# An eight-core conditioned transformer block on Trainium2: values of two units in one 512-column product, and ada rows in four column tiles

## The chip, the cores and the metric

The kernel runs on all 8 cores of one Trainium2 chip, two batches to a core, with no exchange between cores. The metric is device time in microseconds of the slowest core. A measurement is the median of several runs; a profiled execution on the slowest core gives the times of single instructions. The engines are TensorE (PE, with PEld for its weight loads), VectorE (DVE), ScalarE (ACT), GpSimd (POOL) and SyncE (SP, which issues DMAs).

## The reference

Two residual layers act on x of 16 batches, 128 rows and 256 columns. The first is a small masked attention of 8 heads. The second is the one that the change touches:

```python
ada = cond @ ada_w + ada_b
shift1, scale1, gate1, shift2, scale2, gate2 = split(ada, 6)
x1 = ln(x) * (1 + scale1) + shift1
q, k, v = heads(x1 @ qkv_w + qkv_b)          # 16 heads of 128
attn = softmax(q @ k.T * DH ** -0.5)
x = x + gate1 * (concat(attn @ v) @ out_w + out_b)
x2 = ln(x) * (1 + scale2) + shift2
x = x + gate2 * (gelu(x2 @ ffn_w1 + ffn_b1) @ ffn_w2 + ffn_b2)
```

## The kernel before

**Work and order.** Every engine's program is written out by hand, and the engines meet at counting semaphores: an instruction waits until a counter has reached a number. An engine runs its own instructions strictly in the order written; so does each DMA queue. There are no planners.

**Units and pieces.** The 16 heads are 8 units of two heads. A unit's weights come as one DMA of 1 MB into one of four raw slots (SP, L304 to L315); unit 8 is the second MLP matrix, unit 9 the first. A unit has four pieces of 128x512: Q (part 0), K (1), V (2) and the output projection (3). A piece that a fast product uses is split: a cast gives the high part (`high`, ScalarE for even pieces, L798, VectorE for odd ones, L929), and GpSimd subtracts it from the raw piece for the low part (`low`, L335, two operands in SBUF). Each product then is three fp32r products: high times high, low times high, high times low. Units 0 and 1 are projected for Q and K in plain fp32 from the raw pieces; their V is split by GpSimd early on.

**Slots.** High and low parts of Q, K and V lie in a ring of two units (w_hi, w_lo): the piece of unit u+2 takes the place of unit u's. `landed` (L263) makes the cast wait for the products that read the old piece:

```python
eng.wait_ge((pe_q, pe_k, pe_v)[part], unit - RING + 1)
```

pe_v counts finished value products, one to a unit (from unit 2 on), and V's eviction on VectorE counts dve_v.

**Attention steps.** There are 8 steps. Step j scores four (unit, batch, head) groups: batch 0 of unit j+1 and batch 1 of unit j-1 (`parts`, L103). TensorE's loop over j (L705) does, for j from 2 on: values of unit j+1 for both batches (`values`, L622, two accumulations of six 256-column products), weighted values of step j-1 (`weigh_values`, L654), queries and keys of unit j+2 (`project`, L613), the turn of the probabilities of step j (`turn_probs`, L645), the output projection of step j-1 (`result`, L666) and the scores of step j+1 (`attend`, L633). Steps 0, 1, 5 and the two of the tail (L738 on) differ in detail: step 0 does the values of unit 2 around the scores of step 1, step 1 does none, step 5 does batch 0 of unit 7, and batch 1 of unit 7 follows in the tail.

**Softmax.** For step j VectorE takes the maxima (`largest`, L1087), ScalarE the exponentials with their sums (`exponents`, L870, four instructions), VectorE the reciprocals and the multiplication (`normal_probs`, L1092; both operands in SBUF; it counts dve_p, and the page calls its tile V). TensorE turns the probabilities and VectorE copies them back (`turned`, L1105). The weighted values are cast to o_hi by ScalarE (`outputs`, L877), and VectorE subtracts for o_lo (`outputs`, L1099, the page's q_hi at L1102), which `result` waits for. VectorE's loop (L1122) has this order: maxima, casts, multiplication, V's eviction (`values`, L1074), o_lo, keys (`keys`, L1053), turned copy. ScalarE's loop (L891) has exponentials, o_hi, queries, two casts.

**Front.** After the first attention TensorE computes the ada rows (`ada_rows`, L483): 32 copied rows of the condition against three column tiles of 512 ada columns, turns them (L495) and spreads the gates (L503). VectorE adds the biases and makes the scales (`modulations`, L979). `first_values` (L603) computes the values of units 0 and 1. GpSimd's `residual(b)` (L342) prepares the first residual after the low parts of units 3 and 4.

## Time and profile before

| what | us |
|---|---|
| median of 3 runs (116.3 to 117.21) | 116.5 |
| the profiled execution | 116.38 |
| span of its slowest core (core 7), first to last instruction | 114.6 |
| spans of all cores | 113.6 to 114.6 |
| TensorE busy | 107.5 |
| VectorE busy | 83.3 |
| ScalarE busy | 57.7 |
| GpSimd busy | 54.7 |

The profile lists, for each engine, instructions with start and duration from the span's start; several equal ones in a row are merged into one row with their number. The chain of waits follows the work that ended last back to what released each step of it. A TensorE row's duration includes the time to fill and empty the array, so in a stream of products the distance from start to start is the cost. A plain fp32 product appears as two records.

### The profile page before, as it was taken

To read this page: it belongs to the slowest core of one execution; us is meant where nothing else is said; L and a number is where in the kernel's file an instruction comes from. 1 tells how busy PE (TensorE), PEld (TensorE's weight loads), DVE (VectorE), ACT (ScalarE), POOL (GpSimd) and SP (SyncE) were. 2 spreads that over 40 slices of the span, in tenths; PEclk is the share of its full clock that TensorE was granted. 3 is DMA by queue.
4 is the path that set the end of the run, shared out by engine and by line. 5 is a ranking of instruction groups with operands and counts; after the bars stand their busy time and mean duration, and the time that the engine had idled before them with its cause. 6 is when DMAs were issued, how large, how long until landed. Compare 5 with 4: busy or idle time off the path is not lost.

```text
span 114.6 us, 2396 instructions; the slowest of 8 cores (113.6 to 114.6 us)
## 1 busy us (share of the span) xinstructions
PE 107.5 (94%) x904; PEld 95.8 (84%) x904; DVE 83.3 (73%) x179; ACT 57.7 (50%) x166; POOL 54.7 (48%) x57
## 2 busy tenths in 40 slices
PE   7979999999999999979999999999999999799990
PEld 3557566556999999969999999999999987799980
DVE  3387865885778996597994967949866877873672
ACT  4305764657544942850762644626715752582710
POOL 3001317400039588999949369198191130289200
PEclk9999999999999999999999999999999999999998
DMA  2699999996000059999380081000000000000002
GB/s 77 125 307 279 343 320 362 395 286 247 9 0 3 0 137 366 312 297 320 80 309 20 0 306 66 0 0 0 0 6 0 0 0 0 6 6 3 0 0 92
DMA packets 2734, 14.54 MB, mean 127 GB/s; under 512 B 289, under 2 KB 1057, under 8 KB 1314
## 3 DMA queue, kind: packets, MB, share of 16 engines
q1 hardware_dynamic: 2578, 14.25, 38.2%
q10 hardware_dynamic: 144, 0.14, 0.5%
q8 instruction: 7, 0.11, 0.4%
q14 instruction: 5, 0.04, 0.1%
HBM read 14.12 MB, written 0.26 MB: 126 GB/s over the span
## 4 chain that ended last, share of the span: by engine, by line
PE 70%; DVE 13%; DMA 9%; ACT 3%; issue 1%; POOL 1%; SPq 0%; DVEq 0%; ACTq 0%
PE bank L289 30%; DMA raw<-in_weights 7%; PE bank L763 6%; PE bank L641 6%; PE bank L661 5%; PE bank L426 4%; PE bank L453 4%; PE bank L599 3%; DVE mx L953 3%; PE bank L438 3%; DMA X<-in_x 2%; PE bank L651 2%; PE bank L412 2%; PE bank L489 1%; ACT V L873 1%
## 5 line engine op out<-in xcount | busy, mean ns | idle before, releaser
L339 POOL TENSOR_TENSOR w_lo<-raw,w_hi 128x512 fp32r<-128x512 f32 x21 | 26.5, 1289 | 22.5 <-DVE xn L1230 11.9
L873 ACT ACTIVATE V<-bank,nm 128x128 f32<-128x128 f32 x32 | 11.3, 367 | 20.7 <-DVE nm L1089 20.7
L339 POOL TENSOR_TENSOR last_lo<-raw,last_hi 128x512 fp32r<-128x512 f32 x9 | 12.2, 1360 | 6.4 <-DVE V L1097 4.9
L289 PE MATMUL bank<-mod_hi,w_hi 128*128 128x256 f32 x48 | 13.9, 290 | 0.0
L289 PE MATMUL bank<-mod_hi,w_lo 128*128 128x256 f32 x48 | 13.5, 281 | 0.0
L289 PE MATMUL bank<-mod_lo,w_hi 128*128 128x256 f32 x48 | 13.5, 280 | 0.0
L829 ACT ACTIVATE pt<-bank 128x512 f32<-128x512 f32 x16 | 8.5, 599 | 8.0 <-PE bank L438 7.9
L953 DVE TENSOR_REDUCE mx<-bank 128x2 fp32r<-128x512 f32 x16 | 10.0, 683 | 3.3 <-PE bank L426 3.3
L289 PE MATMUL bank<-last_hi,q_hi 128*128 128x256 f32 x56 | 11.1, 295 | 0.8 <-DVE q_hi L1102 0.8
L866 ACT ACTIVATE Q<-bank,qb_s 128x256 f32<-128x256 f32 (+1 forms) x20 | 7.3, 436 | 6.6 <-PE bank L289 5.2
L1089 DVE TENSOR_REDUCE nm<-bank 128x4 f32<-128x512 f32 x8 | 5.5, 690 | 6.4 <-PE bank L641 6.3
L289 PE MATMUL bank<-w_hi,mod_hi 128*128 128x256 f32 x32 | 9.9, 309 | 0.0
L289 PEld LDWEIGHTS bank<-last_hi,q_hi 128*128 128x128 f32 x56 | 8.5, 189 | 1.3 <-DVE q_hi L1102 1.3
L289 PEld LDWEIGHTS bank<-mod_hi,w_lo 128*128 128x128 f32 x48 | 9.1, 189 | 0.0
L289 PEld LDWEIGHTS bank<-mod_hi,w_hi 128*128 128x128 f32 x48 | 9.0, 188 | 0.0
L289 PEld LDWEIGHTS bank<-mod_lo,w_hi 128*128 128x128 f32 x48 | 9.0, 188 | 0.0
L289 PE MATMUL bank<-w_hi,mod_lo 128*128 128x256 f32 x32 | 8.9, 280 | 0.0
L289 PE MATMUL bank<-w_lo,mod_hi 128*128 128x256 f32 x32 | 8.9, 279 | 0.0
L661 PE MATMUL bank<-mask,V 128*128 128x128 f32 x64 | 8.5, 276 | 0.1
L804 ACT CAST w_hi<-raw 128x512 fp32r<-128x512 f32 x15 | 8.5, 626 | 0.0
L641 PE MATMUL bank<-K,Q 128*128 128x128 f32 x64 | 8.5, 276 | 0.0
L763 PE MATMUL bank<-xm,raw 128*128 128x128 f32 x64 | 7.5, 276 | 0.7 <-ACT xm L811 0.7
(141 smaller groups left out, 276.4 us busy)
## 6 DMA issues: line engine op xcount, KB each, us to landing
raw<-in_weights SPq DMA_DIRECT2D x10, 1024.0 KB, 10.2
adaw<-in_ada_w SPq DMA_DIRECT2D x1, 1536.0 KB, 10.0
row<-in_rows SPq DMA_DIRECT2D x1, 1536.0 KB, 22.2
X<-in_x SPq DMA_DIRECT2D x2, 128.0 KB, 3.0
out<-ctxT SPq DMA_DIRECT2D x2, 128.0 KB, 1.7
fst<-in_first ACTq DMA_DIRECT2D x1, 132.0 KB, 2.2
sml<-in_small SPq DMA_DIRECT2D x1, 90.0 KB, 9.9
mrow<-in_cond SPq DMA_DIRECT2D x1, 2.0 KB
```

What stands on the lines that cost most here:

```text
L289: last = nc.tensor.matmul(bank, l(k), r(k), start=(start and i == 0), stop=(stop and i == len(terms) - 1))
L339: pool.tensor_tensor(low_of(unit, c0, PIECE), raw_piece(p), high_of(unit, c0, PIECE).bitcast(F32), ALU.subtract).then_inc(pool_lo, 1)
L426: last = nc.tensor.matmul(ring[(4 * n + h) % RING0][:, kt * DIM:(kt + 1) * DIM], k_rows[r, n, kt * P:(kt + 1) * P], q_rows[r, n, 0:DIM], s ...
L641: last = nc.tensor.matmul(score_bank(j)[:, i * T:(i + 1) * T], Q[:, u % KEPT, i % UH, b, :], K[:, u % KEPT, i % UH, b, :], start=True, sto ...
L661: last = nc.tensor.matmul(out_bank(j)[:, i * T:(i + 1) * T], V[:, u % KEPT, b, i % UH * DH:(i % UH + 1) * DH], pT[:, i, :], start=(i == 0 ...
L763: last = nc.tensor.matmul(Hb[n % len(Hb)][:, c % 2 * T:(c % 2 + 1) * T], raw_of(W1_UNIT, k * MLP + c * P, P), mod[:, k, one[b]], start=(k ...
L804: nc.scalar.copy(high_of(unit, c0, PIECE), raw_piece(p)).then_inc(act_hi, 1)
L829: nc.scalar.activation(pt[:, n % 2, h // 2, h % 2, :], ring[i % RING0][:, :], ACT.Exp, scale=DK ** -0.5).then_inc(act_exp, 1)
L866: last = nc.scalar.activation(dst, Qb[:, i * n:(i + 1) * n], ACT.Identity, bias=qb_s[:, h:h + 1], scale=SC)
L873: last = nc.scalar.activation(probs[:, j % 2, i, :], score_bank(j)[:, i * T:(i + 1) * T], ACT.Exp, bias=nm[:, j % 2, i:i + 1], accum_out=s ...
L953: dve.tensor_reduce(mx[:, i % RING0, :], ring[i % RING0][:, :].rearrange("p (k q) -> p k q", k=2), AX_X, ALU.max, negate=True).then_inc(dv ...
L1089: dve.tensor_reduce(nm[:, j % 2, :], score_bank(j)[:, :].rearrange("p (i k) -> p i k", k=T), AX_X, ALU.max, negate=True).then_inc(dve_mx, 1)
```

## The change

Values are computed for two units at a time, one batch at a time: for units u and u+1 (u even) the six products of 512 columns for batch 0 come after the keys of the odd step u-1, and those for batch 1 at the start of the even step u (for the last pair, in the tail). pe_v and dve_v then count batches of pairs. The V slots of both units of a pair become free only when batch 1 has been computed, so the cast of a V piece waits for a larger count (`landed`). weigh_values waits for the pair's batch. VectorE evicts a pair's batch in one operation: in even steps before o_lo, in odd steps after the keys. ScalarE's very last V cast (unit 8's third piece) moves from step 5 to behind the exponentials of step 7. `first_values` does the same for units 0 and 1, split around `turn_rows`. The ada rows become four column tiles of 384 columns, three turns instead of four, and three VectorE operations instead of six short ones. GpSimd's residual(b) additionally waits for normal_probs(b+1).

```diff
-ADA_BLOCKS = 3
-ADA_ROWS = ADA_BLOCKS * HP
+ADA_BLOCKS = 4
+ADA_COLS = 6 * DIM // ADA_BLOCKS
+ADA_TURNS = ADA_COLS // P
...
             if part < 3 and unit >= WHOLE + RING:
 
-                eng.wait_ge((pe_q, pe_k, pe_v)[part], unit - RING + 1)
+                used = unit - RING
+                eng.wait_ge((pe_q, pe_k, pe_v)[part], used + 1 if part < 2 else used - used % RING + NB)
...
                     pool.wait_ge(dve_gate, 1)
                     pool.wait_ge(pe_oT, GROUPS)
+                    pool.wait_ge(dve_p, b + 2)
                     pool.tensor_tensor(res1[:, b, :], gate[:, b, 0:DIM], row[:, OUT_B:OUT_B + DIM],
                                        ALU.mult).then_inc(pool_r1, 1)
...
                     for k in range(KT):
                         for c in range(ADA_BLOCKS):
-                            last = nc.tensor.matmul(Ab[c * HP:(c + 1) * HP, :],
+                            last = nc.tensor.matmul(Ab[c * HP:(c + 1) * HP, 0:ADA_COLS],
                                                     cond_w[:, k, :],
-                                                    adaw[:, k, c * 2 * DIM:(c + 1) * 2 * DIM], start=(k == 0),
+                                                    adaw[:, k, c * ADA_COLS:(c + 1) * ADA_COLS], start=(k == 0),
                                                     stop=(k == KT - 1))
...
+                    for q in range(ADA_TURNS):
+                        last = nc.tensor.transpose(Abt[:, q * P:(q + 1) * P], ada_s[:, q * P:(q + 1) * P], ident)
...
-                def first_values(b, u):
-
-                    pe.wait_ge(pool_v, 2 * (u + 1))
+                def first_values(b, ks):
+
+                    pe.wait_ge(pool_v, 2 * WHOLE)
                     pe.wait_ge(dve_m, b + 1)
 
-                    def v(of):
-                        return lambda k: first_v(of, u, k * UH * DH, UH * DH)
-                    return products(Vb[:, u * UH * DH:(u + 1) * UH * DH], lambda k: mod_hi[:, k, one[b]],
-                                    lambda k: mod_lo[:, k, one[b]], v(high_of), v(low_of), True, True, range(KT))
+                    def v(of, k):
+                        return of(FIRST_V, 0, WHOLE * PIECE).rearrange("p (u k d) -> p u k d", u=WHOLE, k=KT)[:, :, k, :]
+                    out = Vb[:, :].rearrange("p (u d) -> p u d", u=WHOLE)
+                    for k in ks:
+                        for l, of in ((mod_hi, high_of), (mod_lo, high_of), (mod_hi, low_of)):
+                            last = nc.tensor.matmul(out, l[:, k, one[b]], v(of, k), start=(k == 0 and l is mod_hi and of is high_of),
+                                                    stop=(k == KT - 1 and of is low_of))
+                    return last
...
-                def values(u, batches=range(NB)):
-
-                    pe.wait_ge(pool_lo, low_done(PIECES * u + 2))
-                    for i in batches:
-                        t = one[i]
-                        last = products(Vb[:, i * UH * DH:(i + 1) * UH * DH],
-                                        lambda k: mod_hi[:, k, t], lambda k: mod_lo[:, k, t],
-                                        weight(high_of, u, 2 * PIECE, UH * DH), weight(low_of, u, 2 * PIECE, UH * DH),
-                                        True, True, range(KT))
-                    return last
+                def values(u, b):
+
+                    pe.wait_ge(pool_lo, low_done(PIECES * (u + 1) + 2))
+                    pe.wait_ge(dve_v, u + b)
+                    out = Vb[:, :].rearrange("p (u d) -> p u d", u=RING)
+                    for k in range(KT):
+                        c0 = 2 * PIECE + k * UH * DH
+                        for l, w in ((mod_hi, w_hi), (mod_lo, w_hi), (mod_hi, w_lo)):
+                            last = nc.tensor.matmul(out, l[:, k, one[b]], w[:, :, c0:c0 + UH * DH],
+                                                    start=(k == 0 and l is mod_hi and w is w_hi),
+                                                    stop=(k == KT - 1 and w is w_lo))
+                    last.then_inc(pe_v, 1)
...
-                            pe.wait_ge(dve_v, b + 1 if u < 2 else u + 2 if (u, b) == (UNITS - 1, 1) else u + 1)
+                            pe.wait_ge(dve_v, u - u % RING + b + 1)
...
-                pe.wait_ge(dve_ada, 4)
+                pe.wait_ge(dve_ada, 2)
                 project_whole(Kb, 1, 0).then_inc(pe_k, 1)
-                first_values(0, 0)
+                first_values(0, (0,))
                 turn_rows(0, 1)
-                first_values(0, 1).then_inc(pe_v, 1)
+                first_values(0, (1,)).then_inc(pe_v, 1)
                 attend(0)
...
                 pe.wait_ge(dve_v, 1)
-                first_values(1, 0)
-                first_values(1, 1).then_inc(pe_v, 1)
+                first_values(1, range(KT)).then_inc(pe_v, 1)
...
                 for j in range(STEPS - 2):
                     u = j + 2
-                    if j >= 2:
-                        pe.wait_ge(dve_v, u - 1)
-                        values(u - 1).then_inc(pe_v, 1)
+                    if j and j % 2 == 0:
+                        values(j, 1)
                     if j:
                         weigh_values(j - 1)
                     pe.wait_ge(act_q, u)
                     project(Qb, 0, u).then_inc(pe_q, 1)
                     pe.wait_ge(dve_k, u)
                     project(Kb, 1, u).then_inc(pe_k, 1)
+                    if j % 2:
+                        values(j + 1, 0)
                     turn_probs(j)
                     if j == STEPS - 3:
-                        pe.wait_ge(dve_v, UNITS - 1)
-                        values(UNITS - 1, (0,)).then_inc(pe_v, 1)
                         attend(j + 1)
                         result(j - 1)
                     elif j:
                         result(j - 1)
                         attend(j + 1)
                     else:
-                        pe.wait_ge(dve_v, u)
-                        values(u, (0,))
                         attend(j + 1)
-                        values(u, (1,)).then_inc(pe_v, 1)
 
                 j = STEPS - 1
                 ahead, behind = (0, 1), (2, 3)
                 weigh_values(j - 2)
                 attend(j)
-                pe.wait_ge(dve_v, UNITS)
-                values(UNITS - 1, (1,)).then_inc(pe_v, 1)
+                values(UNITS - RING, 1)
...
-                    act.wait_ge(dve_ada, 5 if use else 2)
+                    act.wait_ge(dve_ada, 3)
...
-                nc.scalar.copy(ada_s[:, :], Ab[0:ADA_ROWS, :]).then_inc(act_ada, 1)
+                nc.scalar.copy(ada_s[:, :], Ab[:, 0:ADA_COLS]).then_inc(act_ada, 1)
...
@@ -893,10 +895,11 @@
                         exponents(j)
                         outputs(j - 1)
                     queries((j + 2,), None)
-                    high(2)
+                    high(2 if j < STEPS - 3 else 1)
                 exponents(STEPS - 2)
                 outputs(STEPS - 3)
                 exponents(STEPS - 1)
+                high(1)
                 outputs(STEPS - 2)
...
+                    turned = Abt[:, 0:ADA_COLS].rearrange("p (q h e b r) -> p h e q b r", q=ADA_TURNS, h=2, e=2, b=NB)
+                    by_half = ada[:, :, :].rearrange("p (h m) b -> p h m b", h=2)
+                    bias = sml[:, S_ADAB:S_ADAB + 8].rearrange("p (h m) -> p h m", h=2)
+                    dve.tensor_tensor(by_half[:, :, 0:3, :], turned[:, :, 0, :, :, 0],
+                                      bias[:, :, 0:3, None].to_broadcast([P, 2, 3, NB]), ALU.add).then_inc(dve_ada, 1)
+                    dve.tensor_tensor(by_half[:, :, 3, :], turned[:, :, 1, 0, :, 0],
+                                      bias[:, :, 3, None].to_broadcast([P, 2, NB]), ALU.add).then_inc(dve_ada, 1)
+                    dve.wait_ge(dve_ada, 2)
+                    dve.tensor_scalar(by_half[:, :, 2:4, :], by_half[:, :, 2:4, :], 1.0, RSTD_SCALE, ALU.add,
+                                      ALU.mult).then_inc(dve_ada, 1)
                     contexts(3)
-                    add_bias(SHIFT2, 2, 2, 1)
-                    add_bias(SCALE2, 2, 0, 2)
-                    dve.wait_ge(dve_ada, 4)
-                    make_scale(SCALE2)
...
+                def values(u, b):
+
+                    dve.wait_ge(pe_v, u + b + 1)
+                    h0, u0 = u * UH * DH, u % KEPT
+                    dve.tensor_tensor(V[:, u0:u0 + RING, b, :], Vb[:, :].rearrange("p (u d) -> p u d", u=RING),
+                                      row[:, V_B + h0:V_B + h0 + RING * UH * DH].rearrange("p (u d) -> p u d", u=RING),
+                                      ALU.add).then_inc(dve_v, 1)
...
@@ -1123,21 +1106,23 @@
                     largest(j)
                     high(1 if j == 1 else 2)
                     normal_probs(j)
-                    values((j + 1,), None)
+                    if j % 2 == 0:
+                        values(j, 1)
                     outputs(j - 1)
                     if j == 1:
                         high(1)
                     keys((j + 2,), None)
+                    if j % 2:
+                        values(j + 1, 0)
                     turned(j)
                 j = STEPS - 1
-                last_values(0)
...
                 outputs(j - 2, slice(2 * T, 4 * T))
-                last_values(1)
+                values(UNITS - RING, 1)
                 normal_probs(j)
                 outputs(j - 1)
```

On TensorE, around step 3 of the kernel before (bank1 takes values, bank6 weighted values, bank4 queries; two thirds of the value products and most of the query products are not shown):

```order
L641 MATMUL bank7<-K,Q 128x128
L289 MATMUL bank1<-w_hi,mod_hi 128x256 [waits pool_lo,dve_v]
L289 MATMUL bank1<-w_hi,mod_lo 128x256
L289 MATMUL bank1<-w_lo,mod_hi 128x256
...
L661 MATMUL bank6<-mask,V 128x128 [waits dve_v,dve_pt]
...
L289 MATMUL bank4<-mod_hi,w_hi 128x256 [waits pool_lo,act_q]
```

The same engine around step 3 of the changed kernel (bank0 takes keys, bank5 the turned probabilities):

```order
L649 MATMUL bank7<-K,Q 128x128
L669 MATMUL bank6<-mask,V 128x128 [waits dve_v,dve_pt]
...
L291 MATMUL bank0<-mod_lo,w_hi 128x256
L636 MATMUL bank1<-w_hi,mod_hi 128x512 [waits dve_v,pool_lo]
L636 MATMUL bank1<-w_hi,mod_lo 128x512
L636 MATMUL bank1<-w_lo,mod_hi 128x512
...
L659 MATMUL bank5<-fst,V0 128x128 [waits dve_p]
```

The values of step 3 have moved from ahead of the weighted values to between the keys and the turn; in step 4 they stand ahead of the weighted values again.

On ScalarE of the changed kernel, from the end of step 3 into step 4 (the first cast is Q's piece of unit 6, the second V's):

```order
L868 ACTIVATE Q<-bank,qb_s 128x256 [waits pe_q]
L868 ACTIVATE Q<-bank,qb_s 128x256
L806 CAST w_hi<-raw 128x512 [waits pe_q,l_raw2]
L806 CAST w_hi<-raw 128x512 [waits pe_v,l_raw2]
L875 ACTIVATE V,sums<-bank,nm 128x128 [waits dve_mx]
```

The same place in the kernel before:

```order
L866 ACTIVATE Q<-bank,qb_s 128x256 [waits pe_q]
L866 ACTIVATE Q<-bank,qb_s 128x256
L804 CAST w_hi<-raw 128x512 [waits pe_q,l_raw2]
L804 CAST w_hi<-raw 128x512 [waits pe_v,l_raw2]
L873 ACTIVATE V,sums<-bank,nm 128x128 [waits dve_mx]
```

Nothing has moved here; the count of pe_v that the second cast waits for has. For unit 6 it was reached by the values of unit 4 at the start of step 3; now it is reached by batch 1 of units 4 and 5 at the start of step 4.

## Rows read from the trace of the kernel before

**Rows 1.** The page's first part, TensorE's line.

```profile
PE 107.5 (94%) x904; PEld 95.8 (84%) x904; DVE 83.3 (73%) x179; ACT 57.7 (50%) x166; POOL 54.7 (48%) x57
```

**Rows 2.** Chain of waits by time, step 3: start us, us, what.

```profile
61.68 1.41 PE bank L289 x12
63.08 0.89 PE bank L661 x8
63.98 2.84 PE bank L289 x24
66.82 0.44 PE bank L651 x4
67.25 1.41 PE bank L289 x12
```

**Rows 3.** Chain of waits by time, step 1 into step 2.

```profile
39.59 7.78 DMA raw<-in_weights
...
47.39 1.27 DVE w_hi L935
...
48.78 1.03 DVE V L1097
...
50.41 0.61 DVE q_hi L1102
...
51.06 1.69 PE bank L289 x12
52.75 1.04 PE bank L641 x8
```

**Rows 4.** Timeline of TensorE, ada rows: start us, us, instruction.

```profile
23.75 1.49 PE L489 MATMUL bank<-adaw,cond_w 128*32 128x512 f32 x9
...
25.06 0.61 PE L489 MATMUL bank<-adaw,cond_w 128*32 128x512 f32 x3
```

**Rows 5.** Chain of waits by time, the context projection of batch 1.

```profile
29.79 0.43 PE bank L481 x2
```

**Rows 6.** Timelines of TensorE and VectorE, step 0; TensorE, result(2).

```profile
43.10 0.60 PE L651 MATMUL bank<-fst,V 128*128 128x128 f32 x4
...
43.30 0.69 DVE L1065 TENSOR_TENSOR K<-bank,sml 128x512 f32<-128x512 f32 x1 [0.16 <-PE bank L289]
...
67.01 0.48 PE L289 MATMUL bank<-last_hi,q_hi 128*128 128x256 f32 x2
```

**Rows 7.** Timelines of ScalarE, GpSimd and VectorE around the softmax.

```profile
58.27 1.15 ACT L804 CAST w_hi<-raw 128x512 fp32r<-128x512 f32 x2
58.97 3.77 POOL L339 TENSOR_TENSOR w_lo<-raw,w_hi 128x512 fp32r<-128x512 f32 x3 [1.67 <-ACT w_hi L804]
62.44 0.37 ACT L873 ACTIVATE V<-bank,nm 128x128 f32<-128x128 f32 x1 [3.03 <-DVE nm L1089]
...
65.16 0.68 DVE L1085 TENSOR_TENSOR V<-bank,row 128x512 f32<-128x512 f32 x1
65.76 0.68 DVE L1102 TENSOR_TENSOR q_hi<-bank,q_hi 128x512 fp32r<-128x512 f32 x1
...
85.38 0.37 ACT L873 ACTIVATE V<-bank,nm 128x128 f32<-128x128 f32 x1 [2.32 <-DVE nm L1089]
...
87.13 0.69 DVE L1097 TENSOR_TENSOR V<-V,rinv 128x512 f32<-128x512 f32 x1
```

**Rows 8.** Timelines of GpSimd and VectorE where they run side by side.

```profile
38.28 1.28 POOL L339 TENSOR_TENSOR last_lo<-raw,last_hi 128x512 fp32r<-128x512 f32 x1 [1.20 <-ACT last_hi L804]
38.41 1.70 DVE L1097 TENSOR_TENSOR V<-V,rinv 128x512 f32<-128x512 f32 x1
...
48.34 0.92 POOL L346 TENSOR_TENSOR oT<-gate,row 128x256 f32<-128x256 f32 x1
```

**Rows 9.** Chain of waits by time, tail.

```profile
86.92 0.89 PE bank L641 x8
...
92.31 0.99 PE bank L289 x6
```

More of the change, by code:

```diff
@@ L156, in build @@
         cond_w = sb("cond_w", [P, KT, HP])
[L157 removed]
+        ada_s = sb("ada_s", [P, ADA_COLS])
         ada = sb("ada", [P, 8, NB])
@@ L497, in turn_ada @@
                     pe.wait_ge(act_ada, 1)
-                    for q in range(4):
-                        last = nc.tensor.transpose(Abt[:, q * ADA_ROWS:(q + 1) * ADA_ROWS], ada_s[:, q * P:(q + 1) * P],
-                                                   ident[0:ADA_ROWS, 0:ADA_ROWS])
+                    for q in range(ADA_TURNS):
+                        last = nc.tensor.transpose(Abt[:, q * P:(q + 1) * P], ada_s[:, q * P:(q + 1) * P], ident)
                     last.then_inc(pe_adaT, 1)
@@ L510, in spread_gates @@
                                                     ident[r0:r0 + HP, at:at + 1].to_broadcast([HP, P]),
-                                                    ada_s[r0:r0 + HP, g * DIM:(g + 1) * DIM], start=True, stop=True)
+                                                    ada_s[r0:r0 + HP, P:P + DIM], start=True, stop=True)
                     last.then_inc(pe_gate, 1)
@@ L1065, in keys @@
                     dve.tensor_tensor(dst, src, bias, ALU.add).then_inc(dve_k, 1)
-                def last_values(b):
-                    dve.wait_ge(pe_v, UNITS + b)
-                    at = V_B + (UNITS - 1) * UH * DH
-                    dve.tensor_tensor(V[:, (UNITS - 1) % KEPT, b, :], Vb[:, b * UH * DH:(b + 1) * UH * DH],
-                                      row[:, at:at + UH * DH], ALU.add).then_inc(dve_v, 1)
-                def values(units, b):
-                    dve.wait_ge(pe_v, b + 1 if b is not None else units[0] + 1)
-                    h0, u0, n = units[0] * UH * DH, units[0] % KEPT, len(units)
-                    src = Vb[:, :].rearrange("p (i d) -> p i d", i=2)
-                    if b is None:
-                        dst = V[:, u0, :, :]
-                        bias = row[:, None, V_B + h0:V_B + h0 + UH * DH].to_broadcast([P, NB, UH * DH])
-                    else:
-                        dst = V[:, u0:u0 + n, b, :]
-                        bias = row[:, V_B + h0:V_B + h0 + n * UH * DH].rearrange("p (u d) -> p u d", u=n)
-                    dve.tensor_tensor(dst, src, bias, ALU.add).then_inc(dve_v, 1)
+                def values(u, b):
[4 more added lines that the diff above has]
+                                      ALU.add).then_inc(dve_v, 1)
                 def largest(j):
@@ L1110, in _ @@
                 dve.wait_ge(l_rows, 16)
-                values((0, 1), 0)
+                values(0, 0)
                 largest(0)
@@ L1117, in _ @@
                 keys((0, 1), 1)
-                values((0, 1), 1)
+                values(0, 1)
                 high(2)
```

15 lines of the change are left out of this document (1 added, 14 removed).

## The prediction

> **What bounds the kernel now.** The page's first part comes first: TensorE is busy for 107.5 us of the 114.6 us span [rows 1], so it is the first suspect. The chain of waits by time says where that holds. In attention steps 2 to 5 the chain is TensorE alone [rows 2]: values 1.41 us, weighted values 0.89, queries and keys 2.84, turn 0.44, result 1.41 and, as everywhere, scores 0.89. That is 7.88 us a step without a gap. There a column saved is time saved, and a wait added costs in full. At 39 to 53 us the chain leaves TensorE [rows 3]: the weights of unit 4 land 7.78 us after they are issued, VectorE casts them, normalises the probabilities of step 1, evicts V and subtracts the low part, and only then does result(0) start, at 51.06. In the front (24 to 38 us) and in the tail (from 87 us) it alternates between TensorE and the softmax engines.
>
> **The change, part by part.** Durations are from the profiled execution: 116.38 us, a span of 114.6 plus 1.8 around it, 0.12 under the median of 116.5. I sum against 116.38.
>
> *Ada rows.* Before, four waves (two k, two records each) of three column tiles start from 23.75 to 25.06, 0.437 apart [rows 4]. 384 columns for 512 should make that 0.328. Four tiles at once is what weigh(n) already does. 4 x 0.109 = 0.44 us. ScalarE's copy of the rows gets shorter too, the three turns replace four, and the additional small bias operation on VectorE ends before TensorE has spread the gates; TensorE has no gap behind this place, so 0.44 carries forward.
>
> *Products of 512 columns.* Twelve of 256 take 1.41 [rows 2], 0.1175 each. No row has a stream of 512-column products of this type. The nearest is a record of 256 fp32 columns in two passes, also 512 columns of array time: 0.43 for two, 0.215 each [rows 5]. The short records (eight in 0.89, 0.111 each) are 0.0065 quicker than the fp32r ones of equal array time. I add that: 0.222, so six are 1.33 and a block of twelve gains 0.08. Bounds: 0.215 (1.29, gain 0.12) and 2 x 0.1175 = 0.235 (no gain). There are eight such blocks: two in first_values, then steps 1 to 5 and the tail.
> By the Trainium skill (TensorE: Matmul & The Clock Gate, Back-to-back issue gap) a product costs N/2.4 ns plus 2.5, 216 ns here; then a block is 1.30 and the total 0.3 us lower. The rule makes 109 ns of 256 columns, the trace has 117.5, so I do not use it.
>
> *Steps 0 and 1.* Ada 0.44 and first_values 0.16 bring turn_probs(0) from 43.10 to 42.5. Step 0 loses its values. So TensorE now waits for keys(2), whose addition started at 43.30 and takes 0.69 [rows 6]: 0.6 earlier it ends at 43.37, and attend(1) starts at 43.42. From there scores 0.89, weighted values 0.89, queries and keys 2.84, values 1.33, turn 0.44, result 1.41 give attend(2) at 51.22, or 51.3 as the chain dates it. It has 52.75 [rows 3]: 1.45 earlier. Is that held up elsewhere? The DMA of unit 4 is released by work that is 0.54 earlier: landing at 46.83, cast until 48.1. The normalisation then has no GpSimd operation beside it (the residual now waits for it), 0.69 instead of 1.03: until 48.95. The subtraction comes right behind, V later; low part at 49.55. TensorE wants it at 49.8. A landing that is not earlier uses up this slack and 0.3 more.
>
> *Steps 2 to 5.* Before, four full blocks and a half, 6.35 us (4.5 x 1.41); now four, 5.32: -1.03.
>
> *The added wait on ScalarE.* This is the part that decides. In an odd step j ScalarE's second cast is the V piece of unit j+3, whose ring slot belongs to unit j+1. Before, that slot was free when values(j+1) of both batches had been computed, at the start of step j or sooner. Now it waits for values(j+1, batch 1), which runs at the start of step j+1, and behind the cast in ScalarE's queue stands exponents(j+1). Let T be the end of attend(j+1), 61.68 in step 3 [rows 2]. There the exponentials started 0.76 after T [rows 7]; now the product ends at T+1.33 and the cast starts at T+1.38. GpSimd starts 0.70 after a cast does (58.27 to 58.97); less 0.07 for the signal a cast is 0.63, and as two take 1.15, what stands behind one starts 0.52 after it. From the exponentials' start to the normalising multiplication it is 85.38 to 87.13, 1.75; so the multiplication is ready 2.27 after the cast [rows 7]. GpSimd subtracts the same piece 0.70 after the cast starts and the next at a pitch of 1.25 (three in 3.77), from 1.95 to 3.22. So the multiplication arrives inside a GpSimd operation.
> What that costs is in the trace: a multiplication issued at 38.41 beside a GpSimd operation that ran from 38.28 to 39.56 ended at 40.11, 0.55 after it; one at 48.78 [rows 3] beside one that ended at 49.26 ended at 49.81, again 0.55 after [rows 8]. Without company it takes 0.69. So it ends at 3.22 + 0.55 = 3.77 after the cast; eviction of V and subtraction of the low part follow (0.60 to the next start and 0.68, the first overlapping by 0.08) [rows 7]: 4.97, with the signal 5.02, or T+6.40. TensorE would start the result at 67.01 - 61.68 = 5.33 after T [rows 2, 6], now 5.25. Wait: 1.15. It happens in steps 2 and 4: +2.30. If the multiplication met no GpSimd operation, it would end at 2.27 + 0.69 = 2.96 and the low part be there at cast + 4.21 = T+5.59, a wait of 0.34; no wait at all would need exponentials that start as before.
> The Trainium skill (SBUF — State Buffer, Who interferes with whom) says that a VectorE operation with two SBUF inputs and a GpSimd one that reads SBUF exclude each other for the whole instruction. By that the full 0.69 would come behind GpSimd, 0.14 more in each of the three places, 0.4 us in all; the rows say 0.55, and I take the rows.
>
> *Other edits.* In odd steps V is now evicted after the keys and before the turn; its product ends late in the step and its reader comes a step later: nothing. residual(b) waits for normal_probs(b+1): unit 4's low parts start near 50.6 instead of 50.37 and are wanted from 54.3 (b=0); for b=1 see the second rival. SP issues unit 8 behind unit 4's low parts, some 1.3 later and 20 us before it is wanted.
>
> *Tail.* Let E be the end of attend(7), 87.81 before [rows 9]. The product behind it grows from 0.71 to 1.33, delaying the turn by 0.62; V's eviction there grows by 0.27. VectorE's queue from there: the turned copy starts at E + 1.33 + 0.44 + 0.05 = E+1.82, then come half a subtraction, V's eviction and the reciprocals (0.61, 0.33, 0.61 and 0.20 to the next start), so the multiplication of step 7 is ready at E+3.57. But ScalarE now casts the last V piece right behind exponents(7). These start at E+0.77 (the maxima 0.69, two signals of 0.04) and take 1.39 of the 1.75 above; the cast starts at E+2.16, GpSimd subtracts from E+2.86 to E+4.13, and the multiplication ends at E+4.68. result(6) can start at 4.68 - 0.08 + 0.68 + 0.05 = E+5.33. Before: 92.31 - 87.81 = 4.50. So +0.83; without the collision E+4.91, +0.41. What follows (the normalisation of batch 0, then the MLP) hangs on that result and is unchanged.
>
> Sum: -1.45 - 1.03 + 2.30 + 0.83 = +0.65, so 117.0 us.
>
> **Rivals.**
> *The multiplications miss GpSimd.* For it: they arrive only 0.32 after the GpSimd operation starts. Against: both intervals count from the same cast. Then the three waits shrink by 0.81, 0.81 and 0.42: 117.0 - 2.0 = 115.0, faster by 1.2%.
> *A third late result, in step 3 (slower).* residual(1) waits for the late normal_probs(2), takes 0.92 and about as much again [rows 8], and so unit 5's subtractions start 1.9 before the end of attend(3) (the step is 8.95 long, the residual ends at T+7.0), where they started 2.7 before (58.97 against 61.68). VectorE's two casts of step 3 then each wait for one (in the trace of before the second did). I get result(2)'s low part about 5.1 after the end of attend(3), against a TensorE that wants it at 5.25. It decides from 5.25 on; if one more GpSimd operation, 1.27, comes in between, it is 1.0 late: 118.0. Against it: GpSimd has nothing else queued there.
> *The long product brings nothing.* At 0.235 the eight blocks lose 8 x 0.08: 117.6. For it: the fp32r products already run above 256/2.4. Against: the records of rows 5.
>
> **How the numbers follow.** Forecast 0.55, first rival 0.2, second 0.15, third 0.1. The forecast's own range is 116.4 to 117.7: the bounds of the product (-0.3, +0.6) and a landing that stays put. The range reaches to the first two rivals: 114.9 to 118.0. About 1% (1.2 us) is what a measurement can tell from no change. Faster by more: 0.2, the first rival. Slower by more: 0.2, namely the second, and the third or the forecast with a little on top. Within: 0.6.
>
> **What would show it.** Right: ada waves 0.33 apart; 512-column products about 0.22 apart; attend(2) near 51.3; in steps 2 and 4 an idle TensorE of about 1.1 us ahead of the result, released by the low part, with the multiplication about 1.5 us long beside a GpSimd subtraction; steps 3 and 5 without a gap. Wrong: multiplications of 0.69 us in steps 2 and 4, ScalarE's exponentials that start 0.75 after the scores there, or a TensorE that waits in step 1 for the weights of unit 4.

## The result, and the profile after

The changed kernel takes 118.53 us (median of 4 runs, 118.33 to 118.65) against 116.48: a ratio of 1.018, interval [1.014, 1.021]. The forecast was 117.0 with a range of 114.9 to 118.0. The profiled execution takes 118.33 with a span of 116.5 us (core 2). In a few executions one die shows a lower granted clock (0.82 to 0.86 over the span, about 130 us); these are left out of the times of e_tail and e_nomeet below, which still spread (118.6 to 120.4, 118.1 to 119.8), so that for these two I go by the stages.

TensorE is busy for 1.1 us longer than in [rows 1], with 45 records fewer:

```profile
PE 108.6 (93%) x859; PEld 93.6 (80%) x859; DVE 82.0 (70%) x176; ACT 56.6 (49%) x166; POOL 53.9 (46%) x57
```

The cores start the ada rows at different moments (23.23 to 23.79 in the profiled execution before, 23.24 to 24.06 after), so I compare stages from that point: for each core, the start of an instruction in TensorE's timeline minus the start of the first ada product (L489 before, L492 after). "End" is the core's span minus the same start; spans are given to 0.1 us, so it is good to 0.05.

| us after the first ada product | attend(1) | attend(2) | attend(3) | attend(4) | attend(5) | attend(6) | turn_probs(7) | end |
|---|---|---|---|---|---|---|---|---|
| before, core 7 (the page's) | 20.50 | 28.92 | 36.88 | 44.75 | 52.64 | 59.81 | 67.70 | 90.85 |
| before, core 0 | 20.51 | 28.13 | 36.39 | 44.27 | 52.15 | 59.33 | 67.22 | 90.40 |
| after, core 2 (the page's) | 19.91 | 27.86 | 36.98 | 44.86 | 53.98 | 60.43 | 69.63 | 92.44 |

The first two lines are the main finding. The prediction's own profile has an attend(2) that only its core has, 0.79 us late. The other seven cores of that execution show it between 28.12 and 28.14; on core 0 VectorE casts unit 4's piece as soon as the maxima are done, with no DMA in the way (timelines of VectorE and TensorE of the kernel before, core 0):

```profile
45.20 0.69 DVE L1089 TENSOR_REDUCE nm<-bank 128x4 f32<-128x512 f32 x1 [0.75 <-PE bank L641]
45.80 1.46 DVE L935 CAST w_hi<-raw 128x512 fp32r<-128x512 f32 x1
...
50.22 0.50 PE L289 MATMUL bank<-last_hi,q_hi 128*128 128x256 f32 x2 [0.19 <-DVE q_hi L1102]
```

There the profile marks 0.19 us of waiting ahead of result(0), where [rows 3] has a landing at 47.37 and a result at 51.06. (From the turn's start to the result's it is 0.79, from 49.43 to 50.22, and 0.35 without a wait, as from 50.06 to 50.41 on core 2 after, so 0.44 is lost.) Waiting for this landing is not rare in itself: on cores 1, 2 and 4 of the same execution the cast waits 0.57, 0.57 and 0.79 us for it, with attend(2) on time. The multiplication starts when the exponentials are done, and a landing that comes before that costs nothing. On core 4 it starts where it does on core 0 (47.70 and 47.67, with ada rows that start at 23.63 and 23.60); timeline of VectorE before, core 4:

```profile
46.70 0.58 DVE L935 CAST w_hi<-raw 128x512 fp32r<-128x512 f32 x1 [0.79 <-DMA raw<-in_weights]
47.48 0.18 DVE L1094 RECIPROCAL rinv<-sums 128x4 f32<-128x4 f32 x1 [0.20 <-ACT V L873]
47.70 1.28 DVE L1097 TENSOR_TENSOR V<-V,rinv 128x512 f32<-128x512 f32 x1
```

Core 7 alone waited longer, 1.36 us, and there attend(2) is late. After the change all cores have attend(2) at 27.85 to 27.89, and core 2 shows no wait ahead of result(0). From a usual core's 28.13 to 27.86 the change gains 0.27, not 1.45.

The ada rows, timeline of TensorE after: what [rows 4] shows in two rows is now one, and the next product, a weighing of the first attention, follows.

```profile
24.06 1.50 PE L492 MATMUL bank<-adaw,cond_w 128*32 128x384 f32 x16
25.37 1.05 PE L456 MATMUL bank<-pt,V 128*32 128x256 f32 x16
```

From 24.06 to the weighing it is 1.31, as forecast (4 x 0.328); attend(0) comes 0.45 sooner (10.17 after the first ada product on core 2, 10.62 on core 7 before). Step 0 has lost its values, and TensorE stands idle there until VectorE has evicted keys(2):

```profile
43.97 1.13 PE L649 MATMUL bank<-K,Q 128*128 128x128 f32 x8 [0.44 <-DVE K L1060]
```

The long products, and step 2 (timelines of TensorE, ScalarE, GpSimd and VectorE after; compare [rows 7]):

```profile
52.73 0.48 PE L636 MATMUL bank<-w_hi,mod_hi 128*128 128x512 f32 x1
53.05 0.40 PE L636 MATMUL bank<-w_hi,mod_lo 128*128 128x512 f32 x1
53.28 0.39 PE L636 MATMUL bank<-w_lo,mod_hi 128*128 128x512 f32 x1
53.51 0.40 PE L636 MATMUL bank<-w_hi,mod_hi 128*128 128x512 f32 x1
53.75 0.40 PE L636 MATMUL bank<-w_hi,mod_lo 128*128 128x512 f32 x1
53.98 0.39 PE L636 MATMUL bank<-w_lo,mod_hi 128*128 128x512 f32 x1
...
54.47 0.62 ACT L806 CAST w_hi<-raw 128x512 fp32r<-128x512 f32 x1 [5.37 <-PE bank L636]
54.99 0.36 ACT L875 ACTIVATE V<-bank,nm 128x128 f32<-128x128 f32 x1
...
55.16 1.28 POOL L341 TENSOR_TENSOR w_lo<-raw,w_hi 128x512 fp32r<-128x512 f32 x1 [1.95 <-ACT w_hi L806]
56.40 1.30 POOL L341 TENSOR_TENSOR last_lo<-raw,last_hi 128x512 fp32r<-128x512 f32 x1
58.42 0.73 POOL L349 TENSOR_TENSOR oT<-gate,row 128x256 f32<-128x256 f32 x1 [0.71 <-DVE V L1080]
...
56.74 1.51 DVE L1080 TENSOR_TENSOR V<-V,rinv 128x512 f32<-128x512 f32 x1
58.17 0.68 DVE L1066 TENSOR_TENSOR V<-bank,row 128x512 f32<-128x512 f32 x1
58.77 0.68 DVE L1085 TENSOR_TENSOR q_hi<-bank,q_hi 128x512 fp32r<-128x512 f32 x1
...
58.31 0.66 PE L659 MATMUL bank<-fst,V 128*128 128x128 f32 x4 [0.20 <-DVE V L1080]
59.51 0.51 PE L291 MATMUL bank<-last_hi,q_hi 128*128 128x256 f32 x2 [0.54 <-DVE q_hi L1085]
```

Read it from the end. The result waits for the low part, that for the eviction of V and the multiplication, and this took 1.51 instead of 0.69 because it met GpSimd's operation of 56.40 to 57.70: it ends at 58.25, 0.55 behind it, as in [rows 8]. ScalarE stood 5.37 us idle until the value product had freed the slot, and the exponentials stand behind its cast. In step 4 the multiplication takes 1.51 too (73.74). Steps 2 and 4 last 9.12 us each, steps 3 and 5 have no gap (7.88 and 6.45).

The long products start 0.2325 apart (53.05 to 53.98 is four intervals), where 0.222 was assumed.

The tail, chain of waits after (compare [rows 9]):

```profile
87.87 0.89 PE bank L649 x8
88.76 1.42 PE bank L636 x6
90.18 0.45 PE bank L659 x4
...
90.65 0.69 DVE mask L1090
91.34 0.33 DVE q_hi L1085
91.67 0.60 DVE V L1066
...
92.39 1.26 DVE V L1080
...
93.69 0.66 PE bank L659 x4
94.35 0.92 PE bank L291 x6
```

From the end of attend(7) at 88.76 to result(6) it is 5.59; before it was 4.50.

On a usual core the change thus loses 92.44 - 90.40 = 2.0 us: 0.27 gained up to attend(2), 1.37 lost in steps 2 to 5 (32.57 for 31.20), 1.31 lost from attend(6) to turn_probs(7) (9.20 for 7.89), of which 0.4 is made up behind it. The 1.37 are two waits of 1.24 (9.12 for 7.88), less the 0.73 by which step 5 is shorter without its half block (6.45 for 7.18), less the 0.38 that step 2 of a usual core had waited before (8.26 for 7.88).

### The profile page after: what moved, and what is told of

It reads as the page before. It is cut to its first block, busy times and chain, and to the rows that moved or that the text cites. A ratio compares the mean times of both kernels' runs of the same rounds, so it can differ in the third digit from the quotient of the medians.

```text
span 116.5 us, 2300 instructions; the slowest of 8 cores (115.7 to 116.5 us)
## 1 busy us (share of the span) xinstructions
PE 108.6 (93%) x859; PEld 93.6 (80%) x859; DVE 82.0 (70%) x176; ACT 56.6 (49%) x166; POOL 53.9 (46%) x57
## 4 chain that ended last, share of the span: by engine, by line
PE 78%; DVE 12%; ACT 4%; DMA 2%; issue 1%; SPq 0%; ACTq 0%
PE bank L291 23%; PE bank L636 7%; PE bank L765 6%; PE bank L649 6%; PE bank L601 6%; PE bank L669 4%; PE bank L429 4%; DVE V L1080 4%; PE bank L456 3%; DVE mx L956 3%; PE bank L441 3%; PE bank L415 3%; ACT V L875 3%; DMA X<-in_x 2%; PE bank L615 2%; PE bank L659 2%
## 5 line engine op out<-in xcount | busy, mean ns | idle before, releaser
L806 ACT CAST w_hi<-raw 128x512 fp32r<-128x512 f32 x15 | 9.0, 638 | 10.7 <-PE bank L636 10.7
L1080 DVE TENSOR_TENSOR V<-V,rinv 128x512 f32<-128x512 f32 x8 | 9.3, 1165 | 0.3
L649 PEld LDWEIGHTS bank<-K,Q 128*128 128x128 f32 x64 | 7.9, 191 | 0.7 <-issue 0.6
L669 PEld LDWEIGHTS bank<-mask,V 128*128 128x128 f32 x64 | 7.9, 191 | 0.5 <-DVE mask L1090 0.3
```

Of the source, the lines that this page charges most:

```text
L649: last = nc.tensor.matmul(score_bank(j)[:, i * T:(i + 1) * T], Q[:, u % KEPT, i % UH, b, :], K[:, u % KEPT, i % UH, b, :], start=True, sto ...
L669: last = nc.tensor.matmul(out_bank(j)[:, i * T:(i + 1) * T], V[:, u % KEPT, b, i % UH * DH:(i % UH + 1) * DH], pT[:, i, :], start=(i == 0 ...
L806: nc.scalar.copy(high_of(unit, c0, PIECE), raw_piece(p)).then_inc(act_hi, 1)
L1080: dve.tensor_tensor(w, w, rinv[:, j % 2, :, None].to_broadcast([P, 4, T]), ALU.mult).then_inc(dve_p, 1)
```

## The experiments

Two kernels, e_before and e_ada, ask about the prediction's first steps; e_split2 about the long product; e_cast, e_nomeet, e_castres and e_castres2 about the waits of steps 2 and 4; e_tail and e_tail2 about the tail; e_best, e_best2 and e_adares combine what had helped. The edits are shown shortened. The stages of all are in one table, each line one core of the profiled execution, read as above:

| kernel, core | attend(2) | attend(3) | attend(4) | attend(5) | attend(6) | turn_probs(7) | end | time, ratio to before, interval |
|---|---|---|---|---|---|---|---|---|
| before, 0 | 28.13 | 36.39 | 44.27 | 52.15 | 59.33 | 67.22 | 90.40 | |
| after, 2 | 27.86 | 36.98 | 44.86 | 53.98 | 60.43 | 69.63 | 92.44 | 118.53, 1.018 [1.014, 1.021] |
| e_before, 0 | 28.13 | 36.38 | 44.27 | 52.14 | 59.32 | 67.21 | 90.33 | 116.29, 0.999 [0.997, 1.001] |
| e_ada, 5 | 27.71 | 35.94 | 43.82 | 51.70 | 58.88 | 66.76 | 89.88 | 115.88, 0.997 [0.993, 1.001] |
| e_split2, 0 | 27.88 | 37.00 | 44.90 | 54.01 | 60.47 | 69.69 | 92.52 | 118.28, 1.015 [1.009, 1.021] |
| e_cast, 0 | 27.87 | 35.76 | 44.12 | 52.01 | 58.82 | 68.10 | 90.98 | 116.92, 1.004 [0.998, 1.009] |
| e_nomeet, 4 | 27.89 | 36.16 | 45.14 | 53.42 | 60.50 | 69.19 | 92.46 | 118.21, 1.021 [1.012, 1.030] |
| e_castres, 0 | 27.89 | 35.78 | 43.66 | 51.55 | 58.69 | 67.97 | 90.94 | 116.75, 1.007 [1.000, 1.015] |
| e_castres2, 0 | 27.87 | 35.76 | 43.64 | 51.53 | 58.37 | 67.66 | 90.54 | 116.44, 0.999 [0.996, 1.002] |
| e_tail, 0 | 27.88 | 37.00 | 44.88 | 53.99 | 60.44 | 69.40 | 92.76 | 119.39, 1.027 [1.018, 1.036] |
| e_tail2, 2 | 27.86 | 36.98 | 44.86 | 53.98 | 60.43 | 69.04 | 92.22 | 118.29, 1.014 [1.009, 1.020] |
| e_best, 0 | 27.88 | 35.77 | 43.65 | 51.54 | 58.72 | 67.73 | 91.22 | 117.02, 1.006 [1.002, 1.009] |
| e_best2, 0 | 27.90 | 35.79 | 43.67 | 51.56 | 59.01 | 67.69 | 91.11 | 116.76, 1.002 [0.999, 1.005] |
| e_adares, 0 | 27.91 | 35.86 | 43.74 | 51.62 | 58.80 | 66.70 | 89.90 | 115.84, 0.996 [0.992, 0.9996] |

**The kernel before once more.** No edit.

> The kernel before, once more. Theory (one core's accident): the long stall of step 1 that the prediction read (unit 4 landing at 46.83, attend(2) 28.9 us after the first ada product) belongs to one core of that one execution; here at least six of eight cores have attend(2) about 28.1 us after it, with a gap of 0.2 us ahead of result(0). Rival (a fixture of the kernel): most cores, or core 7 again, show 28.9. Time 116.5 us, ratio 1.00.

All eight cores have attend(2) at 28.12 to 28.16 (core 7 at 28.14), and the rival falls. (The landing that the prediction read was at 47.37; 46.83 is where it expected it after the change.) Five of the eight wait for the landing here too, by up to 0.93 us (core 0), and attend(2) does not show it. So what only one core of one execution had is a landing so late that it delays attend(2). What made it so late no run shows.

**The ada rows alone,** on the kernel before (all ada hunks of the diff, no other).

> The ada edit alone, on the kernel before. Theory: attend(0) comes 0.44 us sooner after the first ada product (10.19 for 10.62) and the gain reaches the end: 116.1 us, ratio 0.996. Rival (given back in step 1, where the weights of unit 4 do not land sooner): attend(0) as above, but attend(2) moves by less than 0.15 and the time is 116.4.

attend(0) comes 0.43 sooner, attend(2) 0.42, and the end 0.4 (medians of the eight cores, 89.94 for 90.33): the gain reaches the end. The theory holds, though the time (115.88) is not told apart from no change by its interval. Beside this run, the whole change is 0.15 later at attend(2) (27.86 for 27.71): up to there the paired values cost, and all of the 0.27 is the ada rows'. Of the half block that step 0 lost ahead of attend(1), some 0.17 is gained there (attend(1) at 19.91 for 20.08), as TensorE waits for keys(2) instead; step 1, which had half a block, now has a whole one.

**Two products of 256 for one of 512,** in the changed kernel's order.

```
+ for h in range(RING):
      for k in range(KT):
...
-         matmul(out, l[:, k, one[b]], w[:, :, c0:c0 + UH * DH], ...)
+         matmul(out[:, h, :], l[:, k, one[b]], w[:, h, c0:c0 + UH * DH], ...)
```

> The changed kernel with its order kept, but each value product of 512 columns in the steps and the tail (six blocks; first_values stays) made of two of 256, one unit after the other. Theory (the cost of such a product goes with its columns: 0.2325 for 512, 2 x 0.1175 for two of 256): a block of twelve takes 1.41 us, six blocks lose 0.02 us each, the time stays at 118.5, ratio 1.018. Rival (the prediction's: a fixed cost for each product, that the long one saves, 0.08 a block): 118.5 + 0.5 = 119.0.

Every stage is within 0.08 us of the changed kernel's. The long product saves nothing that these stages show.

**ScalarE's V cast behind the exponentials.**

```
  exponents(j)
  outputs(j - 1)
+ if j and j % 2 == 0: high(1)
  queries((j + 2,), None)
- high(2 if j < STEPS - 3 else 1)
+ high(1 if j % 2 else 2)
```

> The changed kernel, with the V cast of an odd step moved behind exponents and outputs of the next step in ScalarE's queue. Theory (the cast ahead of the exponentials makes the two late results): steps 2 and 4 come down from 9.12 to 7.9 us, the normalising multiplication takes 0.69 there, and the time is 118.5 - 2.4 = 116.1, ratio 0.997. Rival (the late result comes from something else, such as GpSimd's order): steps 2 and 4 stay over 8.6 and the time over 117.5.

Steps 2 and 4 last 7.89, as forecast: the cast ahead of the exponentials made both waits. But step 3 now lasts 8.36 and step 5 6.81, 0.48 and 0.36 more than in the changed kernel, and the time comes to 116.92 instead of 116.1. In step 3 (timelines of GpSimd and VectorE, core 0) GpSimd's queue is 1.8 us later against attend(3) than it was, and its subtractions run under VectorE's second cast and multiplication, 1.52 and 1.58 long:

```profile
60.42 4.14 POOL L341 TENSOR_TENSOR w_lo<-raw,w_hi 128x512 fp32r<-128x512 f32 x3
...
61.90 1.52 DVE L940 CAST last_hi<-raw 128x512 fp32r<-128x512 f32 x1
63.33 0.17 DVE L1079 RECIPROCAL rinv<-sums 128x4 f32<-128x4 f32 x1
63.53 1.58 DVE L1082 TENSOR_TENSOR V<-V,rinv 128x512 f32<-128x512 f32 x1
```

**GpSimd kept off the multiplication,** ScalarE's queue as in the changed kernel.

```
+ if p % PIECES == 2 and i in (4, 6, 8):
+     pool.wait_ge(dve_p, STEPS if i == 8 else i - 1)
  low(p)
```

> The changed kernel, where GpSimd starts the low part of the three V pieces concerned only when the normalising multiplication of the next step is done; ScalarE's queue as it was. Theory (the wait has two parts, 0.34 for the cast ahead of the exponentials and 0.81 for the meeting with GpSimd): the multiplication takes 0.69 in steps 2 and 4 and in the tail, these steps last 8.3 us instead of 9.12, the tail loses 0.4, and the time is 118.5 - 2.0 = 116.5, ratio 1.000. Rival (the cast alone makes the wait): steps 2 and 4 stay at 9.1 and the time at 118.5.

The multiplication of step 2 takes 0.69 (timelines of VectorE and GpSimd, core 4), and steps 2 and 4 last 8.27 and 8.28. So the meeting cost 0.85 and the cast ahead of the exponentials 0.39, where the split had 0.81 and 0.34.

```profile
56.64 0.69 DVE L1082 TENSOR_TENSOR V<-V,rinv 128x512 f32<-128x512 f32 x1
...
57.41 1.29 POOL L341 TENSOR_TENSOR w_lo<-raw,w_hi 128x512 fp32r<-128x512 f32 x1 [4.32 <-DVE V L1082]
...
62.93 1.52 DVE L940 CAST last_hi<-raw 128x512 fp32r<-128x512 f32 x1
...
64.57 1.58 DVE L1082 TENSOR_TENSOR V<-V,rinv 128x512 f32<-128x512 f32 x1
```

Yet step 3 now lasts 8.98 and step 5 7.08. GpSimd, held back by 2.3 us, is late by as much for the next step, and the multiplication there meets it (64.57, 1.58). That is a late result in step 3, as in the prediction's second rival, but brought about by pushing GpSimd's queue back. In the tail the multiplication takes 0.69 as well (92.38), and turn_probs(7) comes 0.44 sooner, but the end is where it was (92.46 for 92.44). The time agrees with the rival, for another reason than it gave: the waits went and came back a step later.

**The residuals out of GpSimd's dense stretch,** with the V cast behind the exponentials: first behind unit 7, then one each ahead of pieces (4, 2) and (6, 2).

```
- if i - EARLY in range(NB): residual(i - EARLY)
+ if i == UNITS - 1: residual(0); residual(1)
```

> The run with ScalarE's V cast behind the exponentials, and in addition GpSimd's two residuals moved from behind units 3 and 4 to behind unit 7, where GpSimd is idle. Theory (after the cast is moved, steps 3 and 5 lose 0.48 and 0.36 because GpSimd's queue is full and its subtractions meet VectorE's casts; the residuals are 1.5 us of that queue each): step 3 comes down from 8.36 to 7.9 and step 5 from 6.81 to 6.45, time 116.9 - 0.8 = 116.1. Rival (the queue is set by the V piece itself, which now comes later in it): step 3 stays at 8.36 and the time at 116.9.

```
+ if p in (4 * PIECES + 2, 6 * PIECES + 2): residual(i // 2 - 2)
  low(p)
```

> The run with ScalarE's V cast behind the exponentials, with the two residuals in GpSimd's idle stretches of steps 2 and 4, ahead of its wait for the V piece, one in each. Theory (with the residuals behind unit 7 they held up step 5's multiplication and with it keys(7), 0.69; here GpSimd is idle for 3 us): steps 2 to 4 last 7.9 and step 5 6.5 to 6.8; 116.75 - 0.5 = 116.2, ratio 1.000. Rival (VectorE's two casts of step 5, which meet GpSimd's subtractions at 1.52 each, hold up keys(7) whatever the residuals do): step 5 stays at 6.8 or more, 116.6.

Both also drop the residual's old place and its wait for normal_probs(b+1). That wait had not been felt in e_cast: residual(1) starts there at 58.85, right behind a subtraction, and the multiplication of step 2 is over at 56.04. Step 3 comes down to 7.88 in both, so it was GpSimd's load. Behind unit 7 the residuals run beside step 5's multiplication (80.08, 1.03) and that step grows to 7.14, so that the time misses the 116.1 by 0.6. In the idle stretches they cost nothing, the multiplication takes 0.69, and step 5 still lasts 6.84: ahead of keys(7) stand VectorE's two casts of 1.54 and 1.51, as the rival of that run had it. Steps 2 to 4 are now free of waits, attend(6) comes 0.96 sooner than before, and still the kernel is only as fast as the one before (0.999): from attend(6) to turn_probs(7) it takes 9.29 us against 7.89.

**The tail, two ways.** First the product moved behind weigh_values(6), V evicted behind the low part, the last V cast behind outputs(6) (TensorE's part of the edit):

```
  attend(j)
- values(UNITS - RING, 1)
  turn_probs(j - 1); result(j - 2, ahead); weigh_values(j - 1)
+ values(UNITS - RING, 1)
  result(j - 2, behind)
```

> The changed kernel with the tail rearranged: values(6, batch 1) behind weigh_values(6) instead of ahead of turn_probs(6), V evicted behind the low part of step 6, and ScalarE's last V cast behind outputs(6). Theory (the tail's loss is the long product, V's eviction and the meeting of the multiplication with GpSimd on the way to result(6)): the multiplication of step 7 takes 0.69, and result(6) starts 4.6 us after attend(7) ends instead of 5.53; 118.5 - 0.9 = 117.6, ratio 1.010. Rival (what follows result(6) takes it back: V, now evicted later, makes weigh_values(7) late): 118.2 or more.

The multiplication of step 7 takes 0.69 (90.96), but turn_probs(7), now behind the long product, comes only 0.23 sooner, and the end later, as the rival had it but for another reason: GpSimd's pieces of unit 8 now run where VectorE adds the residual of batch 0 (timelines of VectorE and GpSimd, core 0), 1.16 for 0.42.

```profile
94.82 1.16 DVE L1137 TENSOR_TENSOR ctx<-ctxT,oT 128x256 f32<-128x256 f32 x1
...
94.42 1.28 POOL L341 TENSOR_TENSOR last_lo<-raw,last_hi 128x512 fp32r<-128x512 f32 x1
```

Then TensorE's order as in the changed kernel, but unit 8's third piece in a slot of last_hi that is free in step 5, cast ahead of exponents(7), and V evicted behind the low part as in e_tail (the part for the slot):

```
+ if unit == W2_UNIT and 2 * PIECE <= c0 < 3 * PIECE:
+     return last_part[:, W1_UNIT % LAST_RING, c0 - 2 * PIECE:c0 - 2 * PIECE + n]
```

> The changed kernel with the tail's order on TensorE kept, but the V-sized piece of unit 8 in a slot that is free two steps sooner (so that ScalarE casts it ahead of exponents(7) and GpSimd subtracts it before the multiplication of step 7), and V of the last units evicted behind the low part of step 6. Theory (on the way to result(6) stand V's eviction and the meeting of the multiplication with GpSimd): the multiplication of step 7 takes 0.69, turn_probs(7) follows result(5) without a wait, and from the end of attend(7) to result(6) it is 0.9 us less; 118.5 - 0.8 = 117.7, ratio 1.011. Rival (as in the other tail, GpSimd's last piece now meets the addition of batch 0's residual, or V comes late for weigh_values(7)): 118.4.

The multiplication takes 0.69, and turn_probs(7) comes 0.6 sooner without a wait, but the low part of step 6 then waits for ScalarE's cast of it (timelines of VectorE and TensorE, core 0), and that for weigh_values(6), which stands behind the long product:

```profile
91.58 0.69 DVE L1084 TENSOR_TENSOR V<-V,rinv 128x512 f32<-128x512 f32 x1
93.00 0.69 DVE L1089 TENSOR_TENSOR q_hi<-bank,q_hi 128x512 fp32r<-128x512 f32 x1 [0.73 <-ACT q_hi L888]
...
93.75 0.51 PE L295 MATMUL bank<-last_hi,q_hi 128*128 128x256 f32 x2 [0.26 <-DVE q_hi L1089]
```

So only 0.2 reaches the end, and the time is the rival's (118.29 for its 118.4), by another way: behind the collision stands TensorE's own work, the half block that the pairing has moved from step 5 to here.

**Together.**

e_best has the edits of e_cast, e_castres and e_tail; e_best2 those of e_cast, e_castres2 and e_tail2, and one more:

```
- high(1 if j == 1 else 2)
+ high(1 if j in (1, 5) else 2)
  normal_probs(j)
...
- if j == 1:
+ if j in (1, 5):
      high(1)
```

> All three rearrangements in one kernel: V cast behind the exponentials, residuals behind unit 7, tail rearranged. Theory (their gains are at different places and add): 118.5 - 1.6 - 0.8 - 0.9 = 115.2, ratio 0.990. Rival (the residuals now run beside the softmax of the last steps and cost there what they gave): 116 or more.

> The V cast behind the exponentials, the residuals in GpSimd's idle stretches, the tail of the run with the free slot, and VectorE's second cast of step 5 behind the low part. Theory (gains at different places add): steps 2 to 5 at 7.9, 7.9, 7.9 and 6.5, the tail 0.9 shorter: 116.2 - 0.2 - 0.8 = 115.2, ratio 0.991. Rival (a meeting moves to another place): 116 or more.

The gains do not add: 115.2 was forecast for both, and they take 117.02 and 116.76, as the rivals had it. In e_best the tail gives back as much as in e_tail (its end is 91.22, e_castres has 90.94), and in e_best2 VectorE's second cast, moved behind the low part, makes keys(7) late (step 5 at 7.45, TensorE idle for 0.83 ahead of attend(6)).

**The ada rows, and the residuals in idle stretches, on the kernel before.**

```
+ if p in (6 * PIECES, 7 * PIECES):
+     pool.wait_ge(dve_p, i - 2)
+     residual(i - 6)
- if i - EARLY in range(NB): residual(i - EARLY)
```

> The kernel before with the ada edit alone, and GpSimd's two residuals moved from behind units 3 and 4 into the stretches of steps 3 and 4 in which GpSimd waits for ScalarE, behind the normalising multiplication there. Theory (what TensorE still waits in steps 1 and 2, 0.19 and 0.35 us ahead of the results, is the residuals' time in GpSimd's queue and their meeting with the multiplication): attend(2) and attend(3) come 0.2 and 0.5 us sooner after the first ada product (27.5 and 35.4 for 27.70 and 35.95) and the time is 115.9 - 0.5 = 115.4, ratio 0.992. Rival (unit 4's subtractions, then 2 us sooner, meet VectorE's operations of step 1 instead): attend(3) stays at 35.9 and the time at 115.9, ratio 0.997.

attend(3) comes 0.08 sooner than with the ada rows alone and attend(2) 0.2 later; the end is the same within 0.1. That is mostly the rival. The time, 115.84, is the lowest of the study: clearly below the changed kernel's, but only 0.4% below the one before, with an interval that ends just short of no change, and it is the best of twelve kernels; e_ada is as good within what the intervals tell, with one edit less.

## Why the prediction was wrong

Step by step, by its own terms:

- *Ada rows*, -0.44: right. 0.43 at attend(0), 0.4 at the end with that edit alone.
- *Steps 0 and 1*, -1.45: the first step that failed. It took the stall of [rows 3] for the kernel's. On seven of eight cores, and on all eight of e_before, the landing does not reach attend(2); such a core gains 0.27. Against the page's core it is 28.92 - 27.86 = 1.06; most of the rest is the long products of this stretch (0.2) and attend(1), which starts 0.14 behind the keys and not 0.05. (A slip without weight: 43.30 - 0.6 + 0.69 is 43.39, not 43.37.) The same core also hid that step 2 of the kernel before waits 0.38 on the others. Had the sum started from core 0 it would have had -0.66 here (28.13 to 27.47) and +0.96 in steps 2 to 5, where core 0's step 2 lasts 8.26 and core 7's 7.96 (31.20 to the forecast 32.16): +1.13 in all, 117.6 from the median of 116.5.
- *Long products*, 0.08 a block: the second step that failed, a term that was mis-sized. A block takes 1.39 to 1.42, not 1.33; eight blocks are 0.6 us. The third rival, at 0.1, was right about the product: the prediction took the fp32 rows as the nearest, though it had noticed that the fp32r ones run slower. The Trainium skill (TensorE: Matmul & The Clock Gate, Back-to-back issue gap) has 216 ns for 512 columns, as the gap of a product by itself; the trace has 232.5, and decides.
- *The added wait*, +2.30: right in place and mechanism, and nearly in size. Against 7.88 without a gap, steps 2 and 4 lost 1.24 each, where 1.15 was forecast; e_cast removes all of it, e_nomeet 0.85, the meeting. The Trainium skill (SBUF — State Buffer, Who interferes with whom) lets the second of two such operations wait for the whole of the first; the trace agrees that it waits, but it ends 0.55 behind GpSimd, less than the 0.69 it takes alone.
- *GpSimd has nothing else queued*, the case against the second rival: right for the change as made, step 3 has no gap; but there was little to spare, as e_nomeet shows.
- *Step 1's multiplication without company*: wrong (47.61, 1.33 long, beside unit 3's last subtraction), without effect.
- *Tail*, +0.83: 1.09. The exponentials of step 7 start 0.96 behind attend(7), not 0.77. And its reason was only half the matter: e_tail2 frees the multiplication and gains a fifth of a microsecond at the end, since the low part then waits for a cast of weigh_values(6), which stands behind the longer product.

The sum: 0.6 from the base of another core (0.1 of it from 116.38 to the median), 0.6 from the long products, and about 0.1 each from the two waits, from attend(1) and from what the tail's excess leaves at the end; that is the 1.5 us between 117.0 and 118.53. So two terms made most of the miss, and neither is the one that the prediction called decisive.

What remains open: why these products cost 0.2325, where two-pass fp32 records of equal array time cost 0.215 [rows 5]. No run varied their data type or layout.

## What to carry to other kernels

Read a stall on several cores before you build on it: the page shows the slowest core, and its stall may be longer than any other core's; compare what comes behind the stall, not only the wait, as other work can hide a wait. Count what a regrouping really removes: here no column of work went. Half a block moved from step 5, where it was worth its 0.73 us, to the tail, where it delays result(6); another half moved from step 0, where it had mostly filled a wait, into step 1; and the slots that two units now share put a cast ahead of the exponentials. Where an engine's queue is dense, a wait that is taken out at one place (e_nomeet, e_cast, e_tail) comes back further on.

## What was new of the hardware

A product of 512 fp32r columns costs 0.2325 us in a stream, as good as twice one of 256 (0.1175): the cost goes with the columns, with next to no fixed part to save (0.0025 by these two figures; e_split2 shows none in its stages).

VectorE's casts, with one input, also meet GpSimd: one takes 0.42 alone (timeline of VectorE after), and 1.52 beside a GpSimd subtraction (61.90 in e_cast).

```profile
53.62 0.42 DVE L938 CAST w_hi<-raw 128x512 fp32r<-128x512 f32 x1
```

By the Trainium skill (SBUF — State Buffer, Who interferes with whom) a cast can take the pair of ports that GpSimd uses; the traces agree. Operations that read one operand from PSUM kept their 0.68 (58.77 above, beside GpSimd's residual of 58.42 to 59.15).
